# Times of their own for the four kinds of attention calls, and negated maxima in two buffers

## What was changed

Every step of the attention calls takes its time from a table of its kind of call (AT_OF) where that has one, and from the common AT otherwise; PACE is now an entry of these tables. BREAK adds a pause between the two halves of the "max" and "head" passes. LAG_OF adds to each engine's lag an amount by kind of call, for the steps in BY_CALL; steps of one kind keep the plan's sequence on each engine. The common AT, LAG and FETCH have new values. FIRST replaces SECOND and gives the first three calls their own early steps. The 40 idle transposes after the second call's "v" become 24. The negated maxima alternate between two buffers. The rows of ones of the second and third key stack are written one call later.

```diff
-WARM = 40
+WARM, WARM_NEXT = 40, 24
...
-LAG = {"scalar": {"T": 0.3, "q": 1.4, "k": 0, "v": 1.9, "out_T": 0, "up": 0.9, "head": 0.6, "shift": 1.1, "final_T": 0.5, "out": 1.4, "scale": 2.8, "halve": 0.5},
-       "vector": {"max": 0.5, "q": 2.1, "k": 1.9, "shift": 1.5, "wo": 2.4, "down": 0.3, "turn": 0.8, "ln": 0, "apply": 3.3, "router": 0.3, "rank": 1.3, "pick": 0.6,
-                  "place": 1.0, "up": 3.8, "T": 2.8, "halve": 1.0, "split": 1.8, "ctx": 0.8},
-       "gpsimd": {"mask": 1.3, "bias": 2.0, "ln": 1.8, "gain": 3.6, "q": 3.8, "k": 4.6, "scatter": 0.2},
-       "sync": {"q": 5.4, "k": 4.5, "shift": 0, "store": 2.7, "fetch": 1.5, "context": 0}}
-AT = {"later": 0.0, "pick": 65.9, "place": 68.9, "shares": (68.5, 71.0, 74.2, 77.0), "fill": 76.7, "ln": -10.4, "T": -5.8, "q": 0.4, "k": -0.5, "v": 6.4,
-      "bias": 12.8, "context": 8.9, "max": 14.8, "shift": 28.1, "head": 32.7, "weigh0": 43.9, "weigh1": 50.0, "turn": 52.4, "out_T": 54.8, "wo": 56.5,
-      "ffn_ln": 59.1, "ffn_T": 63.2, "ffn_bias": 67.4, "up": (67.3, 69.2, 75.7, 76.5), "down": (81.4, 82.9), "final_ln": 59.0, "final_T": 64.6,
-      "store": 63.1, "router": 65.6, "rank": 67.4, "scatter": 87.2, "post_ln": -15.4, "ctx": -3.9}
-SECOND = {"ln": -3.0, "T": 1.0, "q": 8.0, "k": 7.0, "v": 9.0}
+LAG = {"scalar": {"T": 0.4, "q": 2.11, "k": 0.34, "v": 1.82, "out_T": -0.19, "up": 1.04, "head": 0.62, "shift": 0.2, "final_T": 0.63, "out": 1.39, "scale": 2.89, "halve": -0.2},
+       "vector": {"max": 0.49, "q": 2.32, "k": 1.84, "shift": 1.04, "wo": 1.42, "down": 1.33, "turn": 0.53, "ln": 0.23, "apply": 2.25, "router": 0.7, "rank": -0.68, "pick": -0.21, "place": 3.56, "up": 2.96, "T": 2.29, "halve": 6.91, "split": 0.56, "ctx": 1.95},
+       "gpsimd": {"mask": 1.64, "bias": 0.77, "ln": 1.5, "gain": 4.24, "q": 3.68, "k": 4.51, "scatter": -3.37},
+       "sync": {"q": 5.15, "k": -0.12, "shift": 0, "store": -0.36, "fetch": 2.87, "context": 0.07}}
+AT = {"later": 0.0, "pick": 67.18, "place": 68.17, "shares": (72.97, 72.06, 73.8, 79.84), "fill": 70.58, "ln": -10.4, "T": -5.8, "q": 0.4, "k": -0.5, "v": 6.4, "bias": 12.8, "context": 8.9, "max": 14.8, "shift": 28.1, "head": 32.7, "weigh0": 43.9, "weigh1": 50.0, "turn": 52.4, "out_T": 54.8, "wo": 56.5, "ffn_ln": 59.41, "ffn_T": 62.99, "ffn_bias": 60.3, "up": (68.21, 69.85, 75.37, 76.71), "down": (81.2, 83.29), "final_ln": 58.64, "final_T": 64.7, "store": 62.41, "router": 65.67, "rank": 69.94, "scatter": 93.13, "post_ln": -15.4, "ctx": -3.9, "max pace": 0.77, "head pace": 1.06}
+FIRST = [{"ln": -21.32, "T": -13.17, "q": 1.25, "k": -4.56, "v": 5.15},
+         {"ln": -14.63, "T": -2.01, "q": 17.29, "k": 6.26, "v": 8.66},
+         {"ln": 14.99, "T": 21.78, "q": 32.42, "k": 31.63, "v": 36.19}]
-PACE = {"max": 0.77, "head": 1.06}
...
-FETCH = {"halves": 1.5, "apart": 2.3, "ffn": 3.7, "contexts": 1.4, "k": 0.9, "q": 1.9, "v": 9.0, "o": 59.5, "split": 8.0, "expert": 5.3}
+FETCH = {"halves": 2.53, "apart": 3.21, "ffn": 4.64, "contexts": 4.47, "k": 2.6, "q": 3.74, "v": 8.71, "o": 60.13, "split": 6.23, "expert": 12.78}
+AT_OF = [{"T": -5.76, "q": 0.65, "k": -0.55, "v": 4.71, "bias": 9.9, "shift": 30.19, "turn": 51.63, "out_T": 54.63, "wo": 56.74, "max": 14.78, "max pace": 0.8, "weigh0": 44.64, "weigh1": 50.22, "ln": -9.7},
+         {"T": -5.69, "q": 0.61, "k": -0.48, "v": 7.03, "bias": 6.29, "shift": 28.86, "turn": 52.57, "out_T": 54.38, "wo": 56.78, "max": 14.82, "max pace": 0.78, "weigh0": 44.06, "weigh1": 49.98, "ln": -9.29, "ctx": -3.25, "context": 9.74},
+         {"T": -5.59, "q": 0.04, "k": -0.6, "v": 6.8, "bias": 3.36, "shift": 30.55, "turn": 52.22, "out_T": 55.07, "wo": 56.78, "max": 14.77, "max pace": 0.75, "head": 32.74, "head pace": 1.07, "weigh0": 43.77, "weigh1": 49.88},
+         {"T": -5.78, "q": 0.7, "k": -1.07, "v": 6.13, "bias": 29.0, "shift": 29.59, "turn": 52.13, "out_T": 54.69, "wo": 56.24, "max": 14.78, "head": 32.77, "weigh0": 42.5, "weigh1": 50.34, "post_ln": -15.71, "context": 7.25}]
+LAG_OF = {"scalar": [{"T": 1.71, "q": -1.01, "k": 1.04, "v": 0.81, "shift": -1.15, "out": -0.82, "out_T": 0.36},
+                     {"T": 1.15, "q": -0.7, "k": 1.33, "v": -1.79, "shift": 1.03, "head": 0.25, "out": -0.05, "out_T": 0.02},
+                     {"T": 0.08, "k": 1.02, "v": 0.1, "shift": -0.74, "head": 0.08, "out": 0.25, "out_T": 0.3},
+                     {"T": 0.19, "q": -0.57, "k": 0.59, "v": 1.75, "shift": 0.52, "head": 0.3, "out": 0.07, "out_T": 0.98}],
+          "vector": [{"max": 0.1, "turn": 0.49, "wo": 2.03, "ln": -10.24, "apply": 0.72, "q": 0.16, "k": 0.09, "shift": -0.04},
+                     {"max": -0.02, "turn": 0.54, "wo": 0.7, "ln": -0.76, "apply": -0.77, "q": -0.33, "k": 0.12, "shift": 1.79},
+                     {"max": 0.74, "turn": 1.12, "wo": 3.23, "ln": 6.56, "apply": 18.4, "q": -0.03, "k": 0.16, "shift": -0.86},
+                     {"max": 0.03, "turn": -0.21, "wo": -0.42, "ln": -2.51, "apply": -10.24, "q": -0.38, "k": -0.01, "shift": 1.28}],
+          "gpsimd": [{"mask": 1.28, "bias": 11.33, "q": 4.23, "k": 0.28},
+                     {"mask": 22.07, "bias": -6.17, "q": 2.16, "k": -0.5},
+                     {"mask": 1.09, "bias": 4.76, "q": 3.69, "k": 0.09},
+                     {"mask": -5.24, "bias": 4.06, "q": 4.29, "k": 0.74}],
+          "sync": [{"q": 3.02, "k": -0.41},
+                   {"q": 2.73, "k": 8.05},
+                   {"q": -0.21, "k": 4.53},
+                   {"q": -3.64, "k": 0.49}],
+          "tensor": [{},
+                     {},
+                     {},
+                     {}]}
+BREAK = {"max": [0.55, 0.85, 0.56, 0.97], "head": [0.0, -0.01, -0.09, -0.23]}
...
+BY_CALL = ("T", "q", "k", "v", "shift", "head", "max", "mask", "out", "out_T", "turn", "wo", "ln", "apply", "bias", "context")
...
@@ -120,18 +143,22 @@
 def plan_call(n):
 
     c, lane = ORDER[n]
-    steps = [(AT[kind], kind, lane, c) for kind in ("T", "q", "k", "v", "bias", "shift", "turn", "out_T", "wo")]
+
+    def at_of(kind):
+        return AT_OF[c].get(kind, AT[kind])
+
+    steps = [(at_of(kind), kind, lane, c) for kind in ("T", "q", "k", "v", "bias", "shift", "turn", "out_T", "wo")]
     if c != 2:
-        steps += plan_norm(AT["post_ln" if c in POST else "ln"], lane, c)
+        steps += plan_norm(at_of("post_ln" if c in POST else "ln"), lane, c)
     if c in IN_HALVES:
-        steps += [(AT["ctx"], "ctx", lane, c)]
+        steps += [(at_of("ctx"), "ctx", lane, c)]
     if not CAUSAL[c] and CONTEXT[c, lane] + CONTEXTS < 2 * B:
-        steps += [(AT["context"], "context", lane, c)]
+        steps += [(at_of("context"), "context", lane, c)]
     for kind in ("max", "head", "mask") if CAUSAL[c] else ("max", "head"):
         pass_of = "max" if kind == "max" else "head"
-        steps += [(AT[pass_of] + PACE[pass_of] * h, kind, lane, (c, h)) for h in range(H)]
+        steps += [(at_of(pass_of) + at_of(pass_of + " pace") * h + (BREAK[pass_of][c] if h >= HALF else 0), kind, lane, (c, h)) for h in range(H)]
     for half in range(2):
-        steps += [(AT[f"weigh{half}"], kind, lane, (c, half)) for kind in ("weigh", "out")]
+        steps += [(at_of(f"weigh{half}"), kind, lane, (c, half)) for kind in ("weigh", "out")]
     if c == 1:
         later = FFN_LATER[lane]
         steps += plan_norm(AT["ffn_ln"] + later, lane, FFN) + [(AT["ffn_T"] + later, "T", lane, FFN), (AT["ffn_bias"] + later, "bias", lane, FFN)]
@@ -143,8 +170,8 @@
         steps += [(at + later, "share", lane, i) for i, at in enumerate(AT["shares"])]
         if lane in (B - 3, B - 2):
             steps += [(AT["fill"] + later, "fill", lane, FINAL)]
-    if n == 1:
-        steps = [(SECOND["ln" if kind == "apply" else kind] - SLOT if kind in SECOND or kind == "apply" else at, kind, lane, arg) for at, kind, lane, arg in steps]
+    if n < len(FIRST):
+        steps = [(FIRST[n]["ln" if kind == "apply" else kind] - n * SLOT if kind in FIRST[n] or kind == "apply" else at, kind, lane, arg) for at, kind, lane, arg in steps]
     return [(n * SLOT + at, kind, lane, arg) for at, kind, lane, arg in steps]
...
-        def run(step, lag):
-
-
-            own = [(when + lag.get(kind, 0), kind, lane, arg) for when, kind, lane, arg in STEPS if kind in step]
-            for _, kind, lane, arg in sorted(own, key=lambda one: one[0]):
-                step[kind](lane, arg)
+        def run(step, lag, of_calls):
+
+            def own_lag(kind, arg):
+                c = arg[0] if isinstance(arg, tuple) else arg
+                return of_calls[c].get(kind, 0) if kind in BY_CALL and c in range(CALLS) else 0
+
+
+            own = [(when + lag.get(kind, 0) + own_lag(kind, arg), kind) for when, kind, lane, arg in STEPS if kind in step]
+            in_turn = {kind: iter([(lane, arg) for _, other, lane, arg in STEPS if other == kind]) for kind in step}
+            for _, kind in sorted(own, key=lambda one: one[0]):
+                step[kind](*next(in_turn[kind]))
...
-        neg_max = sb("neg_max", [P, TILES, H])
```

(27 more changed lines are left out.)

## The program it belongs to

```python
def _attn(...):
    scores = einsum('bqhd,bkhd->bhqk', Q, K) / sqrt(HD)
    if causal: scores = where(mask, scores, -inf)
    a = softmax(scores, axis=-1)
    return einsum('bhqk,bkhd->bqhd', a, V).reshape(...) @ wo + bo

# first layer
h = _layernorm(x, ...);  x = x + _attn(h, h, ..., causal=True)       # kind 0
h = _layernorm(x, ...);  x = x + _attn(h, x_en, ..., causal=False)   # kind 1
h = _layernorm(x, ...);  x = x + (relu(h @ w1 + b1) @ w2 + b2)
# second layer
x = _layernorm(x + _attn(x, x, x, ..., causal=True), ...)            # kind 2
x = _layernorm(x + _attn(x, ctx, ctx, ..., causal=False), ...)       # kind 3
x = _layernorm(x + _moe(x, ...), ...)
```

## Where the time went without the edit

| | |
|---|---|
| median of 3 runs | 1168.4 us (1164.49 to 1168.91) |
| the profiled execution, its span | 1169.92 us, 1168.2 us |
| mean granted TensorE clock | 0.971 |
| TensorE matmul (PE) busy | 1056.1 us, 90% |
| TensorE weight load (PEld) busy | 884.6 us, 76% |
| VectorE (DVE) busy | 837.4 us, 72% |
| ScalarE (ACT) busy | 753.2 us, 64% |
| GpSimd (POOL) busy | 494.0 us, 42% |

### One profiled run, no edit

One profiled execution on the slowest core, in us unless ns is written; L12 is line 12 of the kernel. 1 busy time (PEld: TensorE's weight loads), 2 busy tenths in 40 slices (PEclk: granted clock), 3 DMA queues, 4 the chain that ended last, 5 costly groups with the idle time before them and its releaser, 6 DMA issues. The chain is left out here.

```text
span 1168.2 us, 27503 instructions
## 1 busy us (share of the span) xinstructions
PE 1056.1 (90%) x9297; PEld 884.6 (76%) x9297; DVE 837.4 (72%) x2580; ACT 753.2 (64%) x1609; POOL 494.0 (42%) x732
## 2 busy tenths in 40 slices
PE   7788888899999999999989988998898999999981
PEld 6466666767888888887767666665688999999980
DVE  2776898877666666667677677776366988889856
ACT  4355566667666666655666666555627989899843
POOL 4345645523222221345566455542442343334354
PEclk9799999999999999999999999999989999999995
DMA  8667684774445532447667667661447888988735
GB/s 169 86 96 144 85 119 70 99 102 66 65 65 74 71 49 35 61 56 150 76 101 99 121 99 123 98 103 46 164 152 245 268 274 251 281 250 248 209 55 153
DMA packets 107932, 148.32 MB, mean 127 GB/s; under 512 B 21648, under 2 KB 91536, under 8 KB 101648
## 3 DMA queue, kind: packets, MB, share of 16 engines
q1 hardware_dynamic: 98576, 135.08, 56.1%
q0 software_dynamic: 7344, 9.88, 4.8%
q10 hardware_dynamic: 1872, 1.60, 1.2%
HBM read 74.84 MB, written 20.70 MB: 82 GB/s over the span
## 5 line engine op out<-in xcount | busy, mean ns | idle before, releaser
L1100 ACT ACTIVATE probs<-s 128x384 f32<-128x384 f32 (+1 forms) x512 | 264.3, 540 | 141.5 <-PE s L848 131.1
L1182 DVE TENSOR_REDUCE neg_max<-s 128x2 f32<-128x512 f32 x256 | 168.6, 688 | 67.1 <-PE s L820 60.1
L848 PE MATMUL s<-q_stack,k_stack 98*128 98x256 bf16 (+1 forms) x1024 | 176.0, 261 | 20.9 <-ACT probs L1100 18.9
L679 POOL TENSOR_SCALAR_AFFINE_SELECT probs<-probs 128x256 f32<-128x256 f32 x256 | 105.7, 421 | 170.1 <-ACT probs L1100 169.4
L1179 DVE CUSTOM_DVE_ANT_0 s<-s,mask_qk 128x256 f32<-128x256 f32 x256 | 114.2, 446 | 57.0 <-PE s L817 47.0
L848 PEld LDWEIGHTS s<-q_stack,k_stack 98*128 98x128 bf16 x1024 | 88.5, 99 | 48.6 <-ACT probs L1100 31.9
L870 PE MATMUL pv<-probs,v 128*32 128x256 f32 (+1 forms) x2048 | 112.9, 362 | 1.7 <-POOL probs L679 1.4
L1651 PE MATMUL moe<-rows_hi,e_w_hi 128*128 128x256 f32 (+1 forms) x384 | 108.0, 281 | 1.2 <-DVE rows_lo L1843 1.2
L1651 PE MATMUL moe<-rows_hi,e_w_lo 128*128 128x256 f32 (+1 forms) x384 | 106.7, 278 | 0.0
L1651 PE MATMUL moe<-rows_lo,e_w_hi 128*128 128x256 f32 (+1 forms) x384 | 106.6, 278 | 0.0
L820 PE MATMUL s<-k_stack,q_stack 96*128 96x256 bf16 x512 | 94.6, 276 | 9.1 <-DVE neg_max L1182 7.9
(11 more groups left out here) (280 smaller groups left out, 2981.4 us busy)
## 6 DMA issues: line engine op xcount, KB each, us to landing
k_stack<-k_part SPq DMA_DIRECT2D x192, 128.0 KB, 4.0
w<-in_expert_w SPq DMA_DIRECT2D x24, 1024.0 KB, 5.7
q_stack<-q_part SPq DMA_DIRECT2D x180, 128.0 KB, 6.4
w_next<-in_expert_w SPq DMA_DIRECT2D x22, 1024.0 KB, 5.5
slots_x<-filler SPq DMA_DIRECT2D x8, 518.0 KB, 4.4
cT<-in_context SPq DMA_DIRECT2D x16, 256.0 KB, 6.1
rows<-slots_x SPq DMA_DIRECT2D x15, 256.0 KB, 3.3
e_b<-in_expert_b SPq DMA_DIRECT2D x24, 128.0 KB, 4.1
```

The costliest lines, as they stand in the source:

```text
L679: pool.affine_select(out=blocks, in_=blocks, compare_op=ALU.is_ge, fill=0.0, base=0, pattern=[[0, TILES], [1, P]], channel_multiplier=-1). ...
L848: last = pe.matmul(dst[:, kt * S:kt * S + S - q0], k[:, kt * P:(kt + 1) * P], q[:, q0:S], start=True, stop=True)
L1100: act.activation(probs_of(n, hd)[:, 0:width], s2[hd % 2][:, 0:width], ACT.Exp, scale=SCALE).then_inc(probs_ready, 1)
L1182: dve.tensor_reduce(neg_max[:, :, hd], src[:].rearrange("p (t s) -> p t s", t=TILES), AX_X, ALU.max, negate=True).then_inc(s1_free, 1)
```

## Expected

The prediction took TensorE to bound the kernel from the opening to about 830 us. It summed 1168.4 - 10.4 (waits) - 2.6 (opening) = 1155.4 us and predicted 1155 us, 8 times in 10 between 1144 and 1169 us.

## Measured

The kernel now needs 1.5% less time.

The changed kernel takes 1151.01 us, median of 4 runs (1145.21 to 1156.9), against 1168.66 us before (median of 4, 1164.49 to 1168.92). The ratio is 0.9846, 95% interval 0.9811 to 0.988: 17.7 us less by the medians. Its profiled execution took 1153.71 us, its span is 1151.9 us and its mean granted clock 0.963, where it was 0.971 before.

A forecast was written before the change was run, and what follows sets the result against it.

The forecast's parts named there:

- the sum: Whole kernel: 1168.4 us less 10.4 us for hidden waits and 2.6 us for the opening, giving 1155.4 us.
- TensorE's waits are the prize: Between 80 and 800 us, TensorE's waits for exponentials, maxima and the router's choice, together 41.6 us, show what can be won.
- the full middle: From 340 to 440 us, second kind of call: TensorE busy 99.00 of 100 us, so a new order wins nothing.
- the causal calls and the fourth kind: Where a new order can win; from 640 to 740 us, in the fourth kind, TensorE is busy only 90.36 of 100 us.
- a quarter of 41.6 us of waits can be hidden: Between 80 and 800 us: times by kind and a pause between halves of the maxima hide waits behind projections, 10.4 us.
- the opening gives 2.6 us: Before the first maxima: fewer idle transposes and the second call's queries moved behind save up to 3.7 us, counted as 2.6.
- the danger: In the opening: the first call's queries stand behind a transposition awaiting a norm; their stack may land later; 2.6 counted, not 3.7 us.
- the expert part is untouched: Behind the attention calls: the change leaves the expert part as it was; no gain or loss was counted there.
- the second buffer brings nothing alone: Negated maxima: no gain alone, as the plan still transposes the maxima ahead of the next call's first maximum.
- The strongest way to a slower kernel: Maxima transposed later: a 1.5 us wait for stacked maxima returning in 16 causal calls adds 24 us, giving 1192 us.

## Review

### Why the prediction was right, and where its terms were off

The prediction was 1155 us, 1144 to 1169 us, and faster by over 0.5% with a chance of 0.69; 1151.01 us were measured, 17.7 us less than before. The direction and the range held. Three terms behind them did not, and that the sum (13.0 us less) came so near is partly luck: in the profiled execution the kernel was 27.5 us ahead where the expert part begins, and a fall of the clock took 11.2 us back.

**The main cause** of the shorter time (1151.01 us against 1168.66 us) is that all engines follow new orders of steps that fit each other within each kind of call and across the joins between kinds, so that TensorE, which bounds the attention part, waits less. Its waits for exponentials, maxima and the router's choice between 80 and 800 us fell from 41.6 to 21.6 us. The last call's transposed maxima are copied at 797.2 us instead of 819.6 us, 22.4 us earlier, and the expert part's first product starts 27.5 us earlier. The 5.1 us between these two are not settled: the kernel with only the fourth kind and the router new had 4.2 of them, but two kernels with the old router times had 2.3 and 2.4. That the orders must fit is shown by taking one component away: without the lags by kind, at TensorE's unchanged new order, the kernel took 1213 us; with the kinds' values replaced by their mean 1207 us; with the new plan and the old lags 1234 us; all slower than the 1168 us before. That it is the kinds' orders, with the steps that hang on them, which gain is shown by adding them to the kernel before in parts, on all engines: from the tenth to the 24th call the new second and third kinds took 373.0 us instead of 380.9 us, and from the 27th to the 32nd the new fourth kind 124.8 us instead of 131.7 us, though both kernels as wholes were no faster than before (1176 and 1172 us), as they lost 5.5 to 8.5 us at each seam with an old kind. The first kind alone, with the new opening, gained nothing from the first to the eighth call (155.0 us, 155.2 before): 4.1 us were lost in one step, in which TensorE waited for queries whose copies were issued behind the weights of the feed-forward part.

**That TensorE's waits are the prize, that none lies in the full middle, and that it is won in the causal calls and the fourth kind.** Right in its core. Where TensorE was busy 99.00 of 100 us, the kernel gained little: from the 12th to the 19th call, the end of the second kind and the beginning of the third, 2.5 us, 0.36 us a call. From the first to the eighth call it gained 9.6 us, 1.4 us a call, and from the 24th to the 32nd, in the fourth kind, 7.3 us, 0.9 us a call. But that a call is causal did not decide: the third kind is causal, and from the 16th to the 24th call 4.2 us were gained, 0.5 us a call, no more than in the second kind (4.8 us from the eighth to the 16th).

**That a quarter of 41.6 us of waits can be hidden, 10.4 us.** Mis-sized. 20.0 us of them went, nearly half, and other waits grew by only 1.9 us (8.7 to 10.6 us in the same stretch), so that 18.1 us were gained net. The quarter rested on the thought that filler for short waits would be missed elsewhere; the sums show that it hardly was. Which step filled which wait was not traced.

**That the opening gives 2.6 us.** Wrong in sign. With 16 of 40 idle transposes gone and the second call's queries put behind the first maxima, TensorE was free earlier, at 25.6 us, but it then idled 6.14 us, and the first scores started at 31.72 us instead of 30.56 us. The prediction named the danger, that the first call's queries stand behind a transposition that waits for a norm (they started at 14.04 us, after 11.36 us before), and took off only 1.1 us for it. The shorter work of TensorE was no gain, as it had to wait for the first scores all the same. For what is not named in the trace; the copies of the first queries were issued 0.9 us later than before (19.77 and 18.86 us), which fits. A second cost was not in the prediction: behind the idling TensorE had half its clock, 0.50 from 30 to 35 us where it was 1.00 before, and the same matmul of the first scores took 0.37 us instead of 0.27 us. The first call's maxima were then 3.6 us late, which the second to fourth call made good. No run kept the 40 transposes in the new opening, so how the 3.6 us divide is open.

**That the expert part is untouched.** Its instructions are. But in the profiled execution TensorE was granted 0.51 of its clock, that is almost wholly the lower level of 1.2 GHz, from 855 to 880 us, and this part took 297.4 us instead of 286.2 us. An execution of the same instructions in the same order (one buffer of maxima instead of two) kept 1.00 there and took 286.4 us, with a span of 1139.8 us. The Trainium skill has these two levels in "TensorE: Matmul & The Clock Gate", What's actually happening, and says that the moment at which the clock first rises differs between runs of one kernel. The traces show the two levels (0.50 and 1.00); what differs here is whether the clock falls in mid-kernel at all. Of eight executions of these two kernels two had a mean clock of 0.974, with spans of 1139.8 and 1143.5 us, where the kernel before has 1164.0 us to 1166.8 us at that clock. So at equal clock the change is worth 20 to 27 us, an estimate from these two. The other six had mean clocks of 0.959 to 0.969; of the kernel before, 15 of 39 executions had less than 0.970. One of the six was traced, so that these too lost their time at the join is likely but not shown.

**That the second buffer brings nothing alone.** Right: with one buffer in the changed kernel it took 1152.97 us (1141.49 to 1156.85).

**The strongest way to a slower kernel, waits for the stacked maxima in every causal call.** It didn't come: 2.8 us in all, 1.5 us before. It is real, though: with the new plan and the old lags this wait grew to 9.7 us.

What stays open: whether a common table could gain as much, since the mean of the four is no fair try at one; and what decides whether the clock falls at the join. Filling TensorE's idle gaps there with 19 more transposes (2.30 to 0.74 us, 0.61 us to none, with 0.90 us left ahead of the first product) didn't keep it up (0.59 from 855 to 880 us), and the execution that kept 1.00 had all three gaps (2.36, 0.65 and 0.86 us).

### What to carry to other kernels

In a kernel whose engines run fixed streams, an order is a property of all streams together: read the gain from marks inside a stretch, as a partial adoption can be right inside and lose it all at the seams. Don't judge such a change by taking one table away, and don't expect its parts to add up. Before an engine is freed earlier, look what its next step really waits for; here 5 us of idle transposes and projections less ended as 6.14 us of idling, and as half the clock behind it.

### What the runs showed of the hardware

The granted clock of TensorE fell to half in mid-kernel, for 20 to 27 us, in some executions and not in others. In the 25 us up to the fall TensorE was busy 20.63 us with 175 matmuls, and over the same part of its stream it was busy 20.63 us with 175 matmuls in an execution of the same order whose clock did not fall. In a third, with 19 more transposes and TensorE busy 22.66 of 25 us up to 851.3 us, the fall came at about 856 us, 2.7 us behind the first product. In this kernel such a fall took 9 to 11 us of 1150 us (expert parts of 295.5 and 297.4 us against 286.4 us), more than many changes bring; a single execution of such a program says little about a change of 1%, while the marks of the calls, ahead of the fall, agreed within 1.2 us in three executions of the changed order (797.2, 796.0 and 796.1 us at the last call).

In the opening the clock was at 0.50 from 30 to 35 us behind 6.14 us without a matmul, and at 1.00 there where idle transposes had run up to the first scores.
